# Local attention: loads of value tiles in quarters between the heads, and a new order of the first loads

**Profiler page.** The page is one execution under the profiler, slowest core; times in us unless marked ns, Lnnn a source line. Parts: engine busy times, 40 slices in busy tenths (PEclk is TensorE's granted clock), DMA queues, the critical chain, the costliest instruction groups (busy, mean ns, idle before and its releaser), DMA issues. The chain is left out here.

```text
span 5759.0 us, 139507 instructions
## 1 busy us (share of the span) xinstructions
PE 4732.1 (82%) x48479; PEld 3111.5 (54%) x48479; DVE 3668.9 (64%) x6013; ACT 3790.1 (66%) x5754; POOL 2499.2 (43%) x3013
## 2 busy tenths in 40 slices
PE   6577897997774656887976589999999999999997
PEld 4355665775441335665654345555555555555555
DVE  5567892221212656785435578888888888888883
ACT  5467893442121756886643379888988898889882
POOL 4322222220000432333325456666666666666664
PEclk9788998998776877898987789999999999999999
DMA  4445542112437344553225700101010101010105
GB/s 135 141 104 114 111 92 67 54 55 88 100 77 190 117 129 107 121 120 85 84 85 185 220 1 1 37 0 38 0 37 0 38 0 37 0 38 0 37 0 186
DMA packets 561322, 436.62 MB, mean 76 GB/s; under 512 B 225947, under 2 KB 541469, under 8 KB 548893
## 3 DMA queue, kind: packets, MB, share of 16 engines
q1 hardware_dynamic: 561053, 432.94, 29.2%
HBM read 273.11 MB, written 159.74 MB: 75 GB/s over the span
## 5 line engine op out<-in xcount | busy, mean ns | idle before, releaser
L587 POOL TENSOR_TENSOR ga_p_lo<-ga_p,ga_p_hi 128x512 f16<-128x512 f32 x1280 | 1571.6, 1241 | 814.0 <-ACT ga_p_hi L685 814.0
L704 DVE TENSOR_REDUCE ga_part_max<-ga_mx 128x1 f32<-128x1024 f32 x1045 | 1277.2, 1222 | 361.5 <-PE ga_mx L598 352.9
L684 ACT ACTIVATE ga_p<-ga_st 128x1024 f32<-128x1024 f32 x1025 | 1049.6, 1024 | 343.8 <-PE ga_st L616 283.8
L685 ACT ACTIVATE ga_p_hi<-ga_st 128x1024 f16<-128x1024 f32 x1025 | 1043.9, 1018 | 0.0
L635 PE MATMUL ga_o_ps<-ga_v,ga_p_hi 128*128 128x64 f16 x8192 | 861.2, 195 | 2.5 <-issue 2.5
L633 PE MATMUL ga_o_ps<-ga_v,ga_p_hi 128*128 128x65 f16 x8192 | 859.7, 193 | 1.7
L637 PE MATMUL ga_o_ps<-ga_v,ga_p_lo 128*128 128x65 f16 x8192 | 856.7, 192 | 4.5 <-issue 4.5
L633 PEld LDWEIGHTS ga_o_ps<-ga_v,ga_p_hi 128*128 128x128 f16 x8192 | 762.8, 96 | 148.8 <-issue 35.7
L635 PEld LDWEIGHTS ga_o_ps<-ga_v,ga_p_hi 128*128 128x128 f16 x8192 | 760.0, 97 | 118.0 <-issue 5.6
L614 PE MATMUL ga_st<-ga_q_hl,ga_k_hh 128*128 (+1 forms) x2054 | 782.6, 381 | 36.3 <-ACT ga_p_hi L685 21.5
L616 PE MATMUL ga_st<-ga_q_hm,ga_k_lc 128*128 (+1 forms) x2054 | 782.4, 381 | 0.0
(11 more groups left out here) (193 smaller groups left out, 8399.0 us busy)
## 6 DMA issues: line engine op xcount, KB each, us to landing
l_q<-qk_local SPq DMA_DIRECT2D x136, 256.0 KB, 5.3
l_k<-qk_local SPq DMA_DIRECT2D x136, 256.0 KB, 7.7
qk_local<-f_qks SPq DMA_DIRECT2D x128, 256.0 KB, 2.8
v_local<-f_vs SPq DMA_DIRECT2D x32, 520.0 KB, 3.2
att_local<-l_o SPq DMA_DIRECT2D x32, 512.0 KB, 5.1
t_a<-att_local SPq DMA_DIRECT2D x32, 512.0 KB
x<-t_y SPq DMA_DIRECT2D x128, 128.0 KB
f_x<-x SPq DMA_DIRECT2D x32, 512.0 KB, 4.1
```

The lines of the kernel that those rows point to most:

```text
L587: pool.tensor_tensor(p_lo[kp % RING][:, h, :], p32[kp % RING][:, h, :], p_hi[kp % RING][:, h, :], ALU.subtract).then_inc(low_pool, 1)
L684: act.activation(p32[kp % RING][:, :, :], st[kp % ST][:, :, :], ACT.Exp, scale=exp_scale)
L685: act.activation(p_hi[kp % RING][:, :, :], st[kp % ST][:, :, :], ACT.Exp, scale=exp_scale).then_inc(exp_done, 1)
L704: dve.tensor_reduce(part_max[:, k // KC, k % KC:k % KC + 1], mx[:, :, :].rearrange("p x n -> p (x n)"), AX.X, ALU.max).then_inc(mx_read, 1)
```

**Old kernel.**

| | us |
|---|---|
| median of 3 runs | 5755.94 (5752.47 to 5756.54) |
| profiled execution, its own time | 5761.61 |
| span of its trace | 5759.0 |
| TensorE waiting at the scores' matmul (L949) for the head's keys, both phases | 87.6 |
| TensorE waiting at the first value matmul (L973) for value tiles, both phases, 8 times | 71.8 |
| local phase of layer 0, first head load to last store | 241.6 to 874.9 |
| local phase of layer 2, first head load to last store | 2132.6 to 2630.0 |

**Computes.**

```python
# 8 heads of 32 channels; K = 7 in layer 0, 3 in layer 2
def _nbr_idx(n, k):
    start = np.clip(np.arange(n) - k // 2, 0, n - k)
    return jnp.asarray(start[:, None] + np.arange(k)[None, :])
k_nb = k[:, :, ih, iw, :].reshape(B, NH, H, W, K * K, HD)
v_nb = v[:, :, ih, iw, :].reshape(B, NH, H, W, K * K, HD)
attn = jnp.einsum('bnijd,bnijkd->bnijk', q, k_nb)
attn = jax.nn.softmax(attn, axis=-1)
out = jnp.einsum('bnijk,bnijkd->bnijd', attn, v_nb)
```

**Patch.** Value tiles of the next group are issued a quarter after each head (24 DMAs in layer 0, 16 in layer 2), where they were issued in halves (48 and 32) after two of every four heads. The first quarter of the second group is issued ahead of the first head's end. At the start of the phase the identity matrix is loaded first, the value loads wait only for the zeroing of the value buffers (before: for all constants, which the identity's conversion on ScalarE closes), and the loads of the second head stand between the second and the third quarter of the first group.

```diff
--- before.py
+++ after.py
@@ -824,6 +824,7 @@
     SB = 4
     QUADS = N // 4
     PARTS = 4
+    assert PARTS == HG
     TWO = 2
 
     exp_scale = scale / OPERAND_SCALE ** 2
@@ -853,6 +854,7 @@
 
         consts_in = ph.sem("consts_in")
         consts = ph.sem("consts")
+        v_zeroed = ph.sem("v_zeroed")
         head_loaded = ph.sems("head_loaded", 2)
         v_loaded = [ph.sems(f"v_loaded{x}_", PARTS) for x in range(NHG)]
         sc_ready = ph.sem("sc_ready")
@@ -870,7 +872,7 @@
         head_stored = ph.sems("head_stored", 2)
         block = ph.block()
         PAIRS = HG // 2
-        CONSTS = 1 + SB + NHG
+        CONSTS = 1 + SB
 
         @block.sync
         def _(sp):
@@ -898,29 +900,30 @@
                         sp.dma_start(vwin[x][0:n * wc, t * NC + ch, :],
                                      img[a:a + n, c0:c0 + wc, :]).then_inc(v_loaded[x][t * PARTS // PATCHES], 16)
 
+            def load_part(n):
+
+                group, part = (n + 1) // HG + 1, (n + 1) % HG
+                if group < B * NHG:
+                    load_v(group // NHG, group % NHG, [part])
+
+            sp.dma_start(idt[:, :], ident).then_inc(consts_in, 16)
             load_head(0, 0)
-            sp.dma_start(idt[:, :], ident).then_inc(consts_in, 16)
             sp.dma_start(mask[:, :, :], masks.rearrange("v p n -> p v n").bitcast(BF16)).then_inc(consts_in, 16)
-            sp.wait_ge(consts, CONSTS)
-            load_v(0, 0)
+            sp.wait_ge(v_zeroed, NHG)
+            for part in range(2):
+                load_v(0, 0, [part])
             load_head(1, 1)
+            for part in range(2, PARTS):
+                load_v(0, 0, [part])
+            load_part(-1)
             for n in range(B * heads):
                 u = n % 2
                 sp.wait_ge(out_ready, (n + 1) * QUADS // 2 + TWO)
                 sp.dma_start(out[n // heads, :, :, n % heads * hd:(n % heads + 1) * hd].rearrange("t p f -> p t f"),
                              o_head[u][:, :, :]).then_inc(head_stored[u], 16)
-
                 if n + 2 <= B * heads:
                     load_head(n + 2, u)
-
-                for half in range(2):
-                    last = n - half
-                    parts = range(half * PARTS // 2, (half + 1) * PARTS // 2)
-                    if last == 0:
-                        for x in range(1, NHG):
-                            load_v(0, x, parts)
-                    elif last > 0 and (last + 1) % HG == 0 and last + 1 + heads - HG < B * heads:
-                        load_v(last // heads + 1, last % heads // HG, parts)
+                load_part(n)
             for u in range(2):
                 sp.wait_ge(head_stored[u], 16 * (B * heads // 2) + FREE)
 
@@ -1017,7 +1020,7 @@
             dve.sem_inc(lo_ready, TWO)
             dve.sem_inc(sums_read, TWO)
             for x in range(NHG):
-                dve.memset(vwin[x][:, NC - 1:PATCHES * NC:NC, :], 0.0).then_inc(consts, 1)
+                dve.memset(vwin[x][:, NC - 1:PATCHES * NC:NC, :], 0.0).then_inc(v_zeroed, 1)
             for x in range(SB):
                 dve.memset(p32[x][:, :], 0.0).then_inc(consts, 1)
             dve.wait_ge(consts, CONSTS)
```

**Outcome.** Faster: a run takes 1.7% less time than it did.

| | us |
|---|---|
| before, median of 4 runs | 5754.82 (5752.47 to 5756.54) |
| after, median of 4 runs | 5657.09 (5653.72 to 5667.93) |
| ratio | 0.983, 95% interval 0.9817 to 0.9844 |
| after, profiled execution, its own time | 5667.93 |
| span of its trace | 5665.9 |

The kernel became 97.7 us (1.7%) faster. That lies inside the range, and 12.1 us above the 5645 us that were predicted.

A forecast was written before the change was run, and what follows sets the result against it. It took SyncE's in-order queue in the two local-attention phases as the bound: 61 and 44 us from later heads plus 7 us a phase at the start make 119, less 8 for meeting loads, giving 5645 us, range 5622 to 5680.

The forecast's parts named there:

- the waits for keys: Local-attention phases: blocks of 48 value loads delay head loads, so TensorE waits for keys; the table's 87.6 us are mostly that.
- the pace of undisturbed heads: Late in each local phase, without value loads, two heads take 62.1 us (first layer) and 49.4 us (second).
- The start of the phases: Start of each local-attention phase: value loads begin 5 to 6 us sooner, quarters three and four later; gain 7 us each.
- The free pace of the later heads: Heads after the second never wait; fifteen intervals fall from 527 and 414 us to 466 and 370, gaining 61 and 44.
- The allowance of 8 us: Local-attention phases: 8 us taken off the gain for value tiles and head loads meeting in the DMA queue.
- The way to the other side: Every head waits for loads if 125 to 145 GB/s meets 110 to 120; about 5775 us; slower by over 0.2%: 0.03.

**Why the direction and the mechanism were right and the sum was 12 us too far.**

**What made the kernel faster.** The main cause is the time for which one queue is held by issuing. Before, 48 value loads in a row held SyncE's queue 37.4 us, 46 with the store and loads of a head, where a head's work takes 28 to 34 us in layer 0. The second head was done at 376.2 us, its store was issued at 393.48, and the loads of queries and keys that follow it were late by as much, so TensorE waited for keys: 46.6 us in layer 0 and 41.0 in layer 2, of which about 6 in each belonged to the start. With blocks of 24 or 16 loads behind each head these waits are 0 and 0.9 us. With the value loads in quarters and the first loads in their old order the kernel took 5670.9 us, 86.0 less than before; with half the bytes in the same number of value DMAs, blocks still of 48, the queue was held 38.06 us and the waits for keys stayed at 48.2 and 43.5. The Trainium skill says in "DMA: Bandwidth & Descriptors", section "Issuing engines are not separate DMA queues", that the sequencer's time to initiate a DMA is usually small beside the DMA itself. Here it was not small: 0.78 us for each transfer of some 56 KB, 37.4 us in a row, while the DMA engines were busy 37.6% of the time, and it was this time that held the heads up.

The prediction took its gain from the pace of undisturbed heads and gave the waits for keys as the cause. These waits are a part of it: behind the first head they add up to 75 us in both layers, and the quarters alone shortened the intervals by 89.8. In layer 0, from the end of the first head to that of the eleventh, the kernel with the quarters alone took 53.6 us less than before: 40.3 us of waits for keys were gone, and TensorE needed 295.1 us instead of 307.5 for the same matmuls, at a granted clock of 0.98 instead of 0.90. The clock was 0.50 during the longest wait for keys and 0.53 in the 4.3 us of work behind it. That the waits also cost clock stood in no step of the prediction; the pace from undisturbed heads had it in the sum without naming it.

**The start of the phases, forecast at 7 us each.** Right in size: the first heads ended 5.4 and 7.1 us sooner, and the new order of the first loads alone took the kernel from 5756.9 to 5747.8 us. The value loads began at 250.15 us and not at 256.18, and the wait of 6 us for the second head's keys went away; in return the third quarter, wanted 4.5 us sooner than before (at 298.9 and not at 303.4), came 2 us later (at 314.15 and not at 312.10), since the second head's loads went ahead of it.

**The free pace of the later heads, forecast to give 61 and 44 us.** This is the term that was mis-sized. The fifteen intervals from the end of the first head to that of the last fell from 527.0 and 414.2 us to 478.9 and 378.6 in one profiled execution and 475.2 and 377.7 in another, not to 466 and 370: 84 to 88 us were gained, not 105. The pace of 62.1 us for two heads was read off the last heads of the second image, and those don't contain every kind of step. The intervals between the ends of the heads of layer 0, in us, in the second of these executions of the changed kernel:

```
28.4 35.7 28.3 33.6 28.4 34.5 28.3 40.6 28.4 35.8 28.3 34.4 28.3 33.7 28.3
```

Short and long steps take turns, and 62.1 us is one of each. The eighth step, to the other image, takes 40.6 us where 33.7 were counted, the second 35.7, the tenth 35.8; in layer 2 the eighth takes 32.5 where others take 27.2. In layer 0 the seven long steps took 12 us more than seven of 33.7. The 466 us were a little high in themselves, since fifteen intervals hold eight short steps and seven long ones, 463 us. The eighth, second and tenth steps are long without value traffic too (39.3, 36.8 and 35.9 us in layer 0), and at the image change TensorE waits over 4 us in every kernel for nothing that the profile shows. The waits of TensorE there, before (605 to 620 us), after (560 to 575), and after without later value loads (551 to 566):

```profile
PE l_sc L949 <- issue: 4.5, 1, 4.5
```
```profile
PE l_sc L952 <- issue: 4.6, 1, 4.6
```
```profile
PE l_sc L952 <- issue: 4.2, 1, 4.2
```

The line for before was there to be read: its eighth step took 38.7 us and no wait for keys was in it. The place is where the loop over images goes round. The Trainium skill has a rule for it, in "Runtime: NRT & Kernel Launch", section "Instruction fetch mechanics": a taken branch whose target isn't in the window of loaded instructions must fetch it before the engine goes on. The waits of 4.2 to 4.6 us just behind the jump agree with that, and so does the queue that the profile calls instruction: in the first execution of the changed kernel it moved nothing from 492 to 560 us and one packet in each of 560 to 564 and 564 to 568, and TensorE's wait ended at 563.33. No run here took the jump away, so the fetch as their cause is argued, not shown.

**The allowance of 8 us for value tiles and head loads meeting.** Too large. Without any value load after the first group the fifteen intervals took 474.2 and 377.0 us, against 475.2 and 377.7 with all of them: 1.7 us in both phases. The errors went opposite ways. The pace was put 17 to 21 us too high, which has the 1.7 us in it already, and the start 1.5 us; the 8 us taken off go against them, and 10 to 15 are left. By the medians 111 us were forecast and 97.7 measured, and the measured time, 5657.1 us, lay 12.1 above the 5645 that were predicted. That it came so near owes something to the allowance, whose reason the runs did not bear out.

**The way to the other side.** The prediction's rival was that a quarter of value tiles with every head asks for 125 to 145 GB/s while this mix of transfers sticks at 110 to 120, so that every head waits, for a time of about 5775 us. It did not stick: from 350 to 400 us of the changed kernel the engines moved 144 GB/s at a share of 0.66. The 110 to 120 GB/s of the kernel before were no limit of the DMA engines.

**What to carry to other kernels.**

Where one queue issues everything in order, count the time for which it is held: number of DMAs times the time to issue one, against one turn of the work that needs the next loads. A prefetch that fits on average still stalls when it is issued in a block longer than a turn; spread it so that each turn's block fits, and put the loads that are wanted first at its head. When a pace is read off an undisturbed stretch, check that the stretch holds every kind of step of the loop, outer steps too.

**What the runs showed of the hardware.**

- A block of 48 value DMAs, mostly of 110 rows, took 37.4 to 39.6 us to issue with 520 bytes in a row, and 37.6 to 38.9 us with 260. The rows were the same in number, so halving the bytes took nothing off.
- A wait of TensorE was followed by slow work: the granted clock was 0.50 in the last 8.7 us of a wait of 13.9 us and 0.53 in the 4.3 us behind it; over the ten heads with such waits it was 0.90, without them 0.98.
- The same code of the front phase ran at different paces in different executions. In one trace of the changed kernel the stores of value tiles followed each other by 27.3 us for two at a granted clock of 0.88, in another by 25.0 us for two at 0.96; over the phase that is 11 us. In the trace of the kernel before the clock was 0.87 and the pace the slower one. Over the eight traces of this study the local attention of layer 0 began between 228.7 and 241.6 us. What picks the pace stays open; it moves one kernel's time by more than several of the effects that were studied here.
